# Four-direction selective scan with attention: row sets, direction joints, job loads and score spread changed

## The chip, the cores and the metric

The kernel runs on one core of one Trainium2 chip. Its metric is the device time in microseconds (us) of one execution. The engines are called by their names or by those of the profile: TensorE (PE, its weight loads PEld), VectorE (DVE), ScalarE (ACT), GpSimd (POOL) and SyncE (SP), which here only issues DMA transfers.

## The reference, cut to what matters

Input x is (8, 96, 48, 48) in f32; each of the 8 batches has L = 48 * 48 = 2304 positions. Two residual layers follow each other, each behind a group norm.

```python
# layer 0: four scans over 192 channels (K = 4, N = 16 states, R = 12)
xx, z = split(in_proj_w @ x); z1 = gelu(z); xx = gelu(depthwise3x3(xx) + conv_b)
xs = stack([x_hw, x_wh, x_hw[::-1], x_wh[::-1]])        # four directions
dts, Bs, Cs = split(x_proj_w[k] @ xs[k])                # 12, 16, 16 rows each
delta = softplus(dt_w[k] @ dts + dt_b[k]); A = -exp(A_logs)
h = h * exp(delta_t * A) + (delta_t * u_t) * B_t        # for each channel and state, along L
y_t = sum over states of h * C_t;  ys = y + u * D
y = sum of the four directions in their own order; y = layernorm(y) * z1
x = x + out_proj_w @ y
# layer 1: attention over the positions, 8 heads of 12 channels
q, k, v = depthwise3x3(w_qkv @ x); q, k normalised to length 1
x = x + w_proj @ (softmax(q k^T / sqrt(12)) v)
```

## The kernel before, in words

**Batches.** A batch goes through a front (norm, projections, 3x3 convolution; its results u and the rows for dt, B and C go to device memory), then the scan phase, then the back (layer norm of y, gates, out projection, and q, k, v of the attention). The scan phase of batch b runs beside the attention of batch b - 1; the back of b holds the front of b + 2. Batch 0 has no attention beside it and the front of batch 1 instead; the attention of the last batch runs alone at the end. In order of time there are thus eight scan phases with a back behind each (`batches`, L446).

**Scan phase.** It has four directions (kk = 0 to 3), each of three stretches (q = 0 to 2, `stretches`, L464), each of 24 steps (t). One step handles 8 channels x 16 states, which fill 128 partitions, and one third (768) of the positions; three steps are one tile of 8 channels. What the engines do in step t, each in its own written order:

- SP: `load_delta` (L482), a 384 KB load that repeats 8 rows of delta over the 16 states, for the step five ahead (`LEAD` = 5, six buffers), once the scan of the step before has ended.
- ACT: exp(delta * A) in place (L1238); then the attention's work.
- PE: `broadcast_u` (L1797) spreads delta * u over the states into PSUM (L1803, L1804), two slots.
- DVE: `mult_b` (L1451, L1457) multiplies that by the B rows, then the scan itself, `scan_chunk` (L1460, L1478).
- POOL: multiplies the states by the C rows (L1016). VectorE's scan two steps on reuses the buffer, so it waits for this.
- PE: `sum_tile` (L1806, L1816) sums a tile over the states; DVE evacuates it to `y_acc` (`y_evacuate`, L1480, L1488 or L1490), two tiles behind the scan.

**B and C rows.** A direction needs three thirds of B rows and three of C rows, each a 384 KB load (`load_rep`, L504, L511). The tile `rep` has four slots for B and four for C, so three thirds of one direction and the first of the next fit. The next direction's first third is loaded at the start of the middle stretch (q = 1, both rows, ahead of its step 0); thirds 1 and 2 are loaded behind the last stretch, as soon as the old direction's last uses of their slots have ended (L763 and after). For the first direction of a batch, `enter` (L812) loads the B rows between the stores of the query and key parts, and the C rows once v is transposed.

**Joint of two directions.** After the 24 steps of q = 2, PE runs the last six quarter sums (L1980), DVE the last two evacuations (`directions`, L1538), and after odd directions SP waits for these and issues 16 stores of y (`directions`, L851). The next direction starts with no sums or evacuations in its first six steps.

**Jobs.** Three jobs per stretch (`JOBS`) make one third of delta and delta * u for the next direction (in the last direction for the next batch). SP loads a job's inputs (`load_job`, L548: `job_d`, `job_u`) at steps `LOAD_JOB` = 0, 5, 11 of the stretch; PE multiplies at steps `JOB_START` = 4, 9, 15 (`job`, L1841, L1845); ACT reads the result twice in that step (L1092, L1094) and takes exp and ln in the next; POOL works 3 to 8 steps after the start (`job_split`, L343); SP stores delta 6 and the bf16 parts 11 steps after it. `load_st` (L477) reads the parts back as the input of `broadcast_u`.

**Attention in a stretch.** 72 score matmuls (L1896) go through a ring of two PSUM banks (`SCAN_RING`), shared with the jobs' matmuls, the denominators (step 3) and the projection (step 8). ACT takes the exp of each (L1251), and four matmuls with v (L1828) follow each four scores. `step_scores` (L88) gives three scores to each step; in the first stretch of a batch, where queries and keys are only just stored, it starts at step 6 with four a step (`LATE`). POOL divides at step 5 and adds the residual at step 16.

**Order.** Every engine's stream is written out in the order of t; there is no planner. SP's queue is one order too: whatever waits there holds back the loads behind it, the delta loads among them.

## Time and profile before

| what | value |
|---|---|
| time, median of 3 runs | 10107.55 us (10105.56 to 10118.18) |
| the profiled execution, span from first to last instruction | 10102.8 us |
| busy: PE, DVE | 7866.5 us (78%), 7322.5 us (72%) |
| busy: ACT, POOL | 6466.3 us (64%), 6076.6 us (60%) |
| q1, SP's DMA queue | 1520.71 MB, 48.2% of 16 engines' span |
| read from and written to device memory | 1270.29 MB, 252.44 MB |

The profile is of one execution, and durations in this document come from it; its span stands beside the runs' times because what lies around the span is not profiled. Busy times say how long an engine worked, not what held the others up: stages with different limits are added in them. So the windows view is used below: start and end, length, then the busy time of PE, PEld, DVE, ACT and POOL with their instructions, the granted TensorE clock as a share of full speed, the DMA engines' share and rate. Beside it stand the timeline of one engine (start, us, instruction, operands; a row's last bracket is the idle time before it and what ended that) and the view of the waits.

### The profile page before, as it was taken

How to read it: one execution, taken by the hardware profiler on the slowest of the kernel's cores; microseconds unless marked ns; L12 is line 12 of the kernel's file. 1: busy time of each engine (PE TensorE's matmuls, PEld its weight loads, DVE VectorE, ACT ScalarE, POOL GpSimd, SP SyncE). 2: the span in 40 equal slices, each digit the busy share in tenths (PEclk: the TensorE clock that was granted, in tenths of full speed). 3: DMA queues.
4: the chain of work that ended last, by engine and by line, in shares of the span. 5: the costliest groups of instructions: out<-in, count | busy, mean ns of one | idle time of the engine just before them, and what ended most of it. 6: DMA issues, size and time to landing. Idle time of an engine off the chain costs nothing.

```text
span 10102.8 us, 176447 instructions
## 1 busy us (share of the span) xinstructions
PE 7866.5 (78%) x54736; PEld 2569.1 (25%) x54736; DVE 7322.5 (72%) x6576; ACT 6466.3 (64%) x11830; POOL 6076.6 (60%) x4450
## 2 busy tenths in 40 slices
PE   5576668888788887888778887888878884888768
PEld 2122222222222232222322222222222221222212
DVE  1788848886688866888488875888668895889620
ACT  2343348775577746777477764877468783777578
POOL 0677627774477735777267763877448783777310
PEclk7565579897898978998788987988789995989789
DMA  2556525654356625565256552565345652565300
GB/s 62 165 182 196 182 72 185 190 187 126 123 187 186 186 86 165 186 187 175 74 185 191 186 162 87 187 192 181 113 137 187 193 184 79 187 189 181 109 27 20
DMA packets 767149, 1534.77 MB, mean 152 GB/s; under 512 B 85304, under 2 KB 411428, under 8 KB 757232
## 3 DMA queue, kind: packets, MB, share of 16 engines
q1 hardware_dynamic: 761584, 1520.71, 48.2%
q8 instruction: 471, 7.72, 0.3%
q14 instruction: 486, 3.98, 0.1%
q10 hardware_dynamic: 4608, 2.36, 0.1%
HBM read 1270.29 MB, written 252.44 MB: 151 GB/s over the span
## 4 chain that ended last, share of the span: by engine, by line
PE 37%; issue 19%; DVE 14%; ACT 11%; DMA 9%; POOL 5%; SPq 4%; ACTq 1%; DVEq 0%; POOLq 0%
PE ps L1896 7%; DMA job_u<-u_scratch 6%; PE ps L1828 6%; PE ps L1762 5%; PE ps L1816 5%; ACT probs_buf L1251 4%; DVE rings L1478 4%; DVE ps L1457 3%; DVE job_buf L1478 3%; POOL hc_buf L1016 2%; PE ps L1803 2%; PE ps L1845 1%; PE ps L2012 1%; ACT rings L1238 1%; PE ps L2011 1%
## 5 line engine op out<-in xcount | busy, mean ns | idle before, releaser
L1251 ACT ACTIVATE probs_buf<-ps 128x384 f32<-128x384 f32 x6912 | 3151.0, 491 | 1168.1 <-PE ps L1896 1102.9
L1016 POOL TENSOR_TENSOR hc_buf<-rings,rep 128x768 f32<-128x768 f32 x1152 | 2094.0, 1818 | 1220.6 <-DVE rings L1478 794.6
L1896 PE MATMUL ps<-qp_buf,kp_buf 108*128 108x384 bf16 x6912 | 2282.3, 351 | 616.4 <-ACT probs_buf L1251 283.2
L1016 POOL TENSOR_TENSOR hc_buf<-job_buf,rep 128x768 f32<-128x768 f32 x1152 | 2094.8, 1818 | 979.1 <-DVE job_buf L1478 970.1
L1457 DVE TENSOR_TENSOR ps<-ps,rep 128x768 f32<-128x768 f32 x2304 | 2175.9, 944 | 506.6 <-PE ps L1804 383.3
L1828 PE MATMUL ps<-probs_buf,v_buf 128*13 128x384 f32 x13824 | 1571.1, 529 | 75.0 <-DVE att_buf L1496 43.9
L1816 PE MATMUL ps<-hc_buf,sum_states 128*32 128x144 f32 x24576 | 1496.8, 331 | 145.0 <-POOL hc_buf L1016 111.3
L1803 PE MATMUL ps<-st_buf,pick_channel 96*128 96x512 bf16 x2304 | 1005.5, 436 | 588.4 <-DVE rings L1478 231.0
L1478 DVE TENSOR_TENSOR_SCAN job_buf<-rings,ps 128x768 f32<-128x768 f32 x768 | 1368.4, 1782 | 100.5 <-ACT rings L1238 55.2
L1896 PEld LDWEIGHTS ps<-qp_buf,kp_buf 108*128 108x128 bf16 x6912 | 648.5, 97 | 3087.2 <-ACT probs_buf L1251 2132.5
L1238 ACT ACTIVATE st_buf<-st_buf,a_cols 128x768 f32<-128x768 f32 x1152 | 1062.2, 927 | 88.0 <-DMA st_buf<-delta_scratch 87.8
L1238 ACT ACTIVATE rings<-rings,a_cols 128x768 f32<-128x768 f32 x1152 | 1065.9, 927 | 79.8 <-DMA rings<-delta_scratch 79.7
L1816 PEld LDWEIGHTS ps<-hc_buf,sum_states 128*32 128x32 f32 x24576 | 565.7, 118 | 1033.6 <-issue 926.6
L1478 DVE TENSOR_TENSOR_SCAN rings<-st_buf,job_buf,ps 128x768 f32<-128x768 f32 x384 | 696.2, 1813 | 79.8 <-POOL hc_buf L1016 28.5
L1478 DVE TENSOR_TENSOR_SCAN rings<-rings,job_buf,ps 128x768 f32<-128x768 f32 x384 | 696.1, 1813 | 53.4 <-ACT rings L1238 4.0
L1478 DVE TENSOR_TENSOR_SCAN job_buf<-st_buf,rings,ps 128x768 f32<-128x768 f32 x384 | 695.4, 1811 | 43.2 <-POOL hc_buf L1016 2.2
L1804 PE MATMUL ps<-st_buf,pick_channel 96*128 96x256 bf16 x2304 | 701.0, 304 | 0.0
L1478 DVE TENSOR_TENSOR_SCAN rings<-st_buf,ps 128x768 f32<-128x768 f32 x384 | 672.7, 1752 | 34.8 <-ACT st_buf L1238 20.8
L339 POOL TENSOR_TENSOR rep<-rep,job_buf 96x1152 f32<-96x1152 f32 x128 | 333.3, 2623 | 461.4 <-ACT job_buf L323 461.4
L1092 ACT ACTIVATE job_buf<-ps,dt_bias_a 128x384 f32<-128x384 f32 x192 | 111.3, 580 | 554.0 <-PE ps L1845 553.8
L1803 PEld LDWEIGHTS ps<-st_buf,pick_channel 96*128 96x128 bf16 x2304 | 231.9, 101 | 896.3 <-DVE rings L1478 304.2
L1845 PE MATMUL ps<-job_d,dt_proj_a 12*128 12x384 f32 x384 | 212.7, 639 | 243.4 <-DMA job_u<-u_scratch 243.4
(196 smaller groups left out, 7851.1 us busy)
## 6 DMA issues: line engine op xcount, KB each, us to landing
st_buf<-delta_scratch SPq DMA_DIRECT2D x1152, 384.0 KB
rings<-delta_scratch SPq DMA_DIRECT2D x1152, 384.0 KB
part_scratch<-job_buf SPq DMA_DIRECT2D x1152, 72.0 KB, 3.2
st_buf<-part_scratch SPq DMA_DIRECT2D x192, 432.0 KB, 6.9
rep<-xd_scratch SPq DMA_DIRECT2D x192, 384.0 KB
job_u<-u_scratch SPq DMA_DIRECT2D x192, 192.0 KB
delta_scratch<-job_buf SPq DMA_DIRECT2D x192, 192.0 KB, 4.8
qp_buf<-qk_scratch SPq DMA_DIRECT2D x864, 36.0 KB
```

The lines of the kernel that those rows point to most:

```text
L339: pool.tensor_tensor(dst, dst, tmp[i % 3], ALU.add).then_inc(s["tap_added"], 1)
L1016: pool.tensor_tensor(hc[tile % 2][:, chunk(kk, v)], h_ring[t % 2], rep_third(1, kk, v), ALU.mult).then_inc(s["hc_ready"], 1)
L1238: act.activation(da_ring[t % RD], da_ring[t % RD], ACT.Exp, scale=a_cols[:, bass.ds(q * (2 * TG) + (k * NG * TG + t // SPT), 1)])\
L1251: act.activation(probs[(m % 2) * HG + h], bank(slots["score", p]), ACT.Exp, scale=SCALE)\
L1457: dve.tensor_tensor(u_slot(t), u_slot(t), rep_third(0, kk, t % SPT), ALU.mult)\
L1478: dve.tensor_tensor_scan(o, d0, d1, init, ALU.mult, ALU.add).then_inc(s["h_ready"], 1)
L1762: ins = pe.matmul(square(bank(2 + i, p)), conv_w[i][:, tap * p:(tap + 1) * p], window(pads[i][:, :], tap, 8), start=(tap == 0), stop=(tap ...
L1803: pe.matmul(u_slot(t, 0, 512), pick(t), src[:, 0:512], start=True, stop=True)
L1804: pe.matmul(u_slot(t, 512, SC), pick(t), src[:, 512:SC], start=True, stop=True).then_inc(s["ubc"], 1)
L1816: ins = pe.matmul(ps[32 * j:32 * j + 32, BANK_Y, 0:YP], sum_states[:, 32 * i:32 * i + 32], hc[T % 2][:, col:col + YP], start=(i == 0), sto ...
L1828: ins = pe.matmul(ps[32 * h:32 * h + 13, BANK_PV, 0:PC], v_cols[:, m * HEADS + hg * HG + h, :], probs[(m % 2) * HG + h], start=(m == 0), s ...
L1896: pe.matmul(bank(slots["score", p]), k_parts[:, h, m * 128:(m + 1) * 128], q_ring[:, (kk * NS + q) % 2, h, :], start=True, stop=True).then ...
```

## The change

Rows: `rep` grows from 8 to 12 slots, two full sets of three B and three C thirds, used by turns; the six loads of the next direction stand one by one at steps 4, 7, 10, 13, 16, 19 of the middle stretch; those of a batch's first direction are issued in the back, once the gates are used (`before_enter`). Directions: the last sums, evacuations and y stores of a direction move into the first steps of the next; the load of the second group of parts moves to its step 2; y's stores get a semaphore for each third. Jobs: the first job's load moves to step 20 of the stretch before (`load_next_job`), the others to steps 2 and 9, and the jobs start at 2, 7, 13. Scores: two in a job's step and the one behind it, four in steps 17 to 22, three elsewhere; the first stretch of a batch keeps its four a step.

```diff
+SCORES_AT = tuple(itertools.accumulate((0, 3, 3, 2, 2, 3, 3, 3, 2, 2, 3, 3, 3, 3, 2, 2, 3, 3, 4, 4, 4, 4, 4, 4, 3)))
+REP_STEPS = (4, 7, 10, 13, 16, 19)
+ST_STEP = 2
-LOAD_JOB = (0, 5, 11)
-JOB_START = (4, 9, 15)
+LOAD_JOB = (20, 2, 9)
+JOB_START = (2, 7, 13)
...
-    return range(PER_STEP * t, PER_STEP * (t + 1))
+    return range(SCORES_AT[t], SCORES_AT[t + 1])
...
-        rep = sb("rep", [128, 2 * (SPT + 1) * SC])
+        rep = sb("rep", [128, 4 * L])
...
-            slot = j * (SPT + 1) + (i - kk) % (SPT + 1)
+            slot = ((kk + 1) % 2 * 2 + j) * SPT + i
...
+            def load_next_job(b, kk, q, more):
+                if q + 1 == NS:
+                    if kk + 1 == K and not more:
+                        return
+                    b, kk, q = (b, kk + 1, 0) if kk + 1 < K else (b + 1, 0, 0)
+                else:
+                    q = q + 1
+                if kk + 1 < K:
+                    load_job(b, b * K + kk + 1, KS_ORDER[kk + 1], q, 0)
+                elif more:
+                    load_job(b + 1, (b + 1) * K, KS_ORDER[0], q, 0)
...
-                if same and q == 1:
-                    if kk:
-                        sp.wait_ge(s["hc_ready"], kidx * DSTEPS)
-                    load_rep(b, kk + 1, 0)
+                if same and q == 1 and kk:
+                    sp.wait_ge(s["hc_ready"], kidx * DSTEPS)
+                    apart(sp)
+                if q == 1 and kk == 0 and ab is not None:
+                    sp.wait_ge(s["v_tr"], (ab + 1) * 5)
+                    apart(sp)
...
-                    if prep and t in LOAD_JOB:
+                    if prep and t in LOAD_JOB[1:]:
                         load_job(nb, kidx + 1, nk, q, LOAD_JOB.index(t))
+                    if t == LOAD_JOB[0]:
+                        load_next_job(b, kk, q, more)
...
+                    if kk == 2 and q == 0 and 5 <= t < 9:
+                        sp.wait_ge(s["y_ev"], kidx * NT)
+                        store_y(1, NS - 1, 4 * (t - 5), 4 * (t - 4))
...
+                    if same and q == 1 and t in REP_STEPS:
+                        third, j = divmod(REP_STEPS.index(t), 2)
+                        load_rep(b, kk + 1, third, (j,))
+                    if q == 0 and kk and t == ST_STEP:
+                        sp.wait_ge(s["ubc"], kidx * DSTEPS)
+                        load_st(kk, 1)
...
-                elif same:
-                    sp.wait_ge(s["ubc"], (kidx + 1) * DSTEPS)
-                    load_st(kk + 1, 1)
-                    for c in range(1, SPT):
-                        sp.wait_ge(s["hc_ready"], (kidx + 1) * DSTEPS - (SPT - c))
-                        load_rep(b, kk + 1, c)
...
             def before_enter(b, fb):
+                sp.wait_ge(s["g_ready"], b * NPC)
+                apart(sp)
+                for i in range(SPT):
+                    load_rep(b, 0, i)
...
-                    if kk % 2:
-                        sp.wait_ge(s["y_ev"], (kidx + 1) * NT)
-                        store_y(kk, NS - 1, 0, 8 if kk + 1 == K else 16)
+                sp.wait_ge(s["y_ev"], (b + 1) * K * NT)
+                store_y(K - 1, NS - 1, 0, 8)
...
-                        if kk == 2 and first and t == 2 * SPT:
-                            dve.wait_ge(s["y_stored"], b * (2 * NS * 256) + NS * 256)
+                        if kk == 2 and t == 2 * SPT:
+                            dve.wait_ge(y_stored[q], b * 512 + 256)
...
+                            if first and T < 0:
+                                y_evacuate(kidx - 1, NS - 1, T + 2 * TG, (kk - 1) % 2)
...
                     elif not first:
                         sum_tile(kidx, q - 1, T + 2 * TG, i)
+                    elif kk:
+                        sum_tile(kidx - 1, NS - 1, T + 2 * TG, i)
...
-    nc = bacc.Bacc("TRN2", target_bir_lowering=False, num_devices=1)
+    nc = bacc.Bacc("TRN2", target_bir_lowering=False, num_devices=1, dynamic_dma_scratch_size=1024)
```

Left out above: the stores of the parts in `enter` now follow each other without row loads between them, the waits of the first two steps of a direction in the other engines are dropped only where a batch starts, the load of the last keys' third moves three steps into the next stretch, and the jobs at the very start of the program load a little earlier.

## Rows read from the trace of the kernel before

**Rows 1.** The page, first line: the profiled span.
```profile
span 10102.8 us, 176447 instructions
```
**Rows 2.** Windows: us, busy (count) by engine, granted clock, DMA share, GB/s; scan phases.
```profile
3875.10:4785.20 910.10, 757.50 (x6336) 235.10 (x6336) 785.76 (x681) 694.43 (x1324) 703.20 (x524) 0.90 0.59 186
...
8574.30:9469.70 895.40, 746.98 (x6312) 225.47 (x6312) 785.74 (x681) 678.98 (x1288) 663.87 (x471) 0.91 0.57 181
sum 7258.70, PE 5914.72 PEld 1843.52 DVE 6290.90 ACT 5200.77 POOL 5580.66; mean PE 739.34 PEld 230.44 DVE 786.36 ACT 650.10 POOL 697.58
```
**Rows 3.** Windows, batch 3, its twelve stretches in order, three for each direction.
```profile
3875.10:3959.90 84.80, 60.71 (x492) 18.54 (x496) 65.64 (x56) 52.93 (x106) 55.80 (x41) 0.80 0.63 199
3959.90:4032.50 72.60, 63.18 (x545) 19.56 (x537) 65.40 (x59) 59.66 (x115) 58.68 (x45) 0.95 0.60 186
4032.50:4107.60 75.10, 62.37 (x559) 20.48 (x559) 65.78 (x60) 57.41 (x110) 60.67 (x46) 0.93 0.58 178
4107.60:4181.70 74.10, 63.59 (x509) 19.57 (x505) 65.39 (x57) 59.30 (x114) 57.21 (x43) 0.91 0.60 191
4181.70:4258.00 76.30, 64.51 (x533) 19.53 (x532) 65.59 (x58) 58.63 (x112) 58.97 (x45) 0.89 0.59 188
4258.00:4333.90 75.90, 63.84 (x556) 20.44 (x559) 65.81 (x59) 57.43 (x110) 60.76 (x46) 0.90 0.64 197
4333.90:4418.40 84.50, 64.41 (x513) 19.75 (x505) 65.41 (x56) 59.26 (x114) 57.13 (x43) 0.87 0.59 185
4418.40:4491.20 72.80, 62.68 (x533) 19.32 (x532) 65.43 (x58) 58.57 (x112) 58.91 (x45) 0.93 0.60 188
4491.20:4566.10 74.90, 62.66 (x556) 20.34 (x559) 65.94 (x60) 57.51 (x110) 60.78 (x46) 0.92 0.60 182
4566.10:4646.10 80.00, 67.98 (x513) 19.92 (x505) 65.72 (x57) 59.44 (x114) 57.21 (x43) 0.84 0.58 184
4646.10:4714.50 68.40, 60.33 (x532) 18.93 (x532) 65.21 (x59) 58.37 (x112) 59.02 (x45) 0.98 0.61 195
4714.50:4786.00 71.50, 61.23 (x516) 18.73 (x515) 65.24 (x58) 55.91 (x107) 58.79 (x45) 0.90 0.49 151
```
**Rows 4.** Windows, direction 3: batch 7 middle (no jobs); batch 0 first, middle.
```profile
9336.20:9403.60 67.40, 58.84 (x525) 17.77 (x524) 65.11 (x58) 53.41 (x100) 45.66 (x27) 0.97 0.52 169
...
1001.70:1074.40 72.70, 39.71 (x280) 12.39 (x280) 65.02 (x55) 26.20 (x35) 55.13 (x41) 0.52 0.59 194
1074.40:1141.60 67.20, 42.36 (x312) 13.61 (x312) 64.90 (x58) 26.56 (x36) 56.96 (x43) 0.50 0.60 195
```
**Rows 5.** Timeline of VectorE, batch 3, joint of directions 1 and 2.
```profile
4332.13 0.31 DVE L1488 TENSOR_TENSOR y_acc<-ps,y_acc 128x144 f32<-128x144 f32 x1 [4.03 <-PE ps L1816]
...
4340.99 0.97 DVE L1457 TENSOR_TENSOR ps<-ps,rep 128x768 f32<-128x768 f32 x1 [5.31 <-DMA rep<-xd_scratch]
```
**Rows 6.** Timeline of VectorE, first steps of batch 3's scan phase.
```profile
3886.28 1.81 DVE L1478 TENSOR_TENSOR_SCAN rings<-st_buf,job_buf,ps 128x768 f32<-128x768 f32 x1 [4.06 <-POOL hc_buf L1016]
...
3904.21 0.31 DVE L1490 COPY y_acc<-ps 128x144 f32<-128x144 f32 x1 [6.47 <-PE ps L1816]
```
**Rows 7.** Waits in batch 3's scan phase: us in total, times, longest.
```profile
PE ps L1845 <- DMA job_u<-u_scratch: 24.0, 7, 8.3
...
PE ps L1896 <- DMA kp_buf<-qk_scratch: 6.6, 1, 6.6
```
**Rows 8.** Timeline of TensorE, batch 3, before and after a job's wait.
```profile
4189.08 0.84 PE L1828 MATMUL ps<-probs_buf,v_buf 128*13 128x384 f32 x8
...
4198.11 1.48 PE L1828 MATMUL ps<-probs_buf,v_buf 128*13 128x384 f32 x8
```
**Rows 9.** Windows, batch 3: transfers queued at a joint; first stretch, late steps.
```profile
4340.00:4346.00 6.00, 3.44 (x13) 1.20 (x14) 4.17 (x5) 1.31 (x2) 1.79 (x1) 0.50 0.51 202
...
3943.00:3959.90 16.90, 16.25 (x152) 5.10 (x148) 16.26 (x15) 14.81 (x31) 15.70 (x13) 1.00 0.62 208
3933.00:3943.00 10.00, 8.86 (x79) 2.85 (x83) 8.54 (x9) 9.28 (x20) 7.60 (x7) 1.00 0.62 216
```

More of the change, by code:

```diff
@@ L270, in build @@
         ks_loaded = [sem(f"ks_loaded{i}") for i in range(SPT)]
+        y_stored = [sem(f"y_stored{i}") for i in range(NS)]
         def piece(c):
@@ L757, in stretch @@
                     load_st(kk, 2 * q + 3)
[L758 to L765 removed]
+                elif not same and more:
                     store_job(kidx + 1, 0, NS - 1, 2)
[L767 to L768 removed]
             def store_part(b, o, r):
@@ L882, in back @@
                     front_step(fb, 0, 19)
-                sp.wait_ge(s["y_stored"], (b + 1) * (2 * NS * 256))
-                apart(sp)
+                for q in range(NS):
+                    sp.wait_ge(y_stored[q], (b + 1) * 512)
+                    apart(sp)
                 sp.dma_start(y[0], y_dram[0, 0:DA, :]).then_inc(s["y_loaded"], 16)
@@ L1011, in stretch @@
                                 pool.wait_ge(rep_loaded[1][v], 16 * (kidx + 1))
-                            if v == 0 and not (first and tile < 2):
+                            if v == 0 and not (first and kk == 0 and tile < 2):
                                 pool.wait_ge(s["hc_used"], kidx * (NG * TG) + q * (2 * TG) + (tile - 1))
@@ L1464, in scan_chunk @@
                 dve.wait_ge(s["da_ready"], X + 1)
-                if not (first and t < 2):
+                if not (first and kk == 0 and t < 2):
                     dve.wait_ge(s["hc_ready"], X - 1)
-                if not (first and t == 0):
+                if not (first and kk == 0 and t == 0):
                     dve.wait_ge(s["h_ready"], X)
@@ L1799, in broadcast_u @@
                 X = kidx * DSTEPS + q * BODY + t
-                if not (first and t < 2):
+                if not (first and kk == 0 and t < 2):
                     pe.wait_ge(s["h_ready"], X - 1)
@@ L1979, in directions @@
                     stretches(pe, lambda q, first: stretch(b, kk, q, first, ab, more))
[L1980 to L1981 removed]
+                for n in range(8 * TG - 6, 8 * TG):
+                    sum_tile(b * K + K - 1, NS - 1, n // 4, n % 4)
                 last_leftover(ab, fb)
```

51 lines of the change are left out of this document (24 added, 27 removed).

## The prediction, made before the result was known

> **What bounds the kernel now.** I read the page first for the span [rows 1]. Then I cut the span into the eight scan phases, one per batch, with busy times by window: together they hold 7258.7 us, and batch 3, with attention beside it, takes 910.1 us [rows 2]; the seven batches ahead of the last average 909.0 (7258.7 less 895.4, over 7). The back stage between phases and the attention of the last batch hold the rest; the change touches them only at their edges.
>
> Next I cut one batch into its twelve stretches of 24 scan steps [rows 3]. VectorE is busy 65.2 to 65.9 us in every one of them, whether the stretch lasts 68.4 or 84.8 us. So VectorE's work is fixed, and what differs is waiting. How fast can a stretch be? Two rows answer: attention without jobs takes 67.4 us, jobs without attention 67.2 us [rows 4], which is 2.8 us a step. Attention and jobs together reached 68.4 us once [rows 3]. Twelve stretches at 67.4 us would be 809 us, so some 100 us a batch are waits.
>
> Where they lie is told by the order of instructions. At the joint of two directions VectorE waits 4.0 us for the last state sums, then 5.3 us in the second step for B rows that were only loaded at the end of the old direction [rows 5]. In the first stretch of a batch it waits 4.1 us for GpSimd, which has no C rows yet, and 6.5 us for state sums [rows 6], which TensorE issues only after it has waited 6.6 us for the first keys [rows 7]. In the middle stretch TensorE stands still up to 8.3 us for a job's inputs, 24.0 us per batch in seven waits [rows 7]. Afterwards TensorE runs at half clock: eight value matmuls take 1.48 us instead of 0.84 us [rows 8]. Transfers are never far from full either: 0.57 to 0.64 of the engines' time, 178 to 199 GB/s [rows 3].
>
> **The change part by part.** Step 1, directions joined. The two sums and evacuations no longer stand between directions, and all six row loads are there. Before, VectorE idles 4.0 and 5.3 us at the shown joint [rows 5]. What is late next is an ordinary boundary between two stretches; the 68.4 us stretch begins with one, and its whole excess over 67.4 us is 1.0 us [rows 3, 4]. The y stores of direction 1 no longer hold SP back at the joint; they go to steps 5 to 8 of the next direction, where the y evacuations they wait for are two steps old. VectorE's new wait per third of y is for stores issued a whole stretch earlier or, for the last third, two stretches earlier: nothing. Bounds for all this: the gain is at least the 4.0 us of one drain per joint, at most the whole excess of the stretch behind the joint (84.5 - 67.4 = 17.1 us in direction 2 [rows 3, 4]).
>
> Step 2, job 0 loaded at step 20 of the stretch before instead of step 0 of its own, needed at step 2 instead of 4: six steps ahead instead of four. The new wait on SP is for GpSimd's "times_u" of the old job 2, due at step 17; behind it stand the delta loads, five steps ahead, so a wait of a few us is covered. I take the 24.0 us [rows 7] as mostly gone. Bounds: 0 to 24 us of TensorE time, and up to as much again through its slow clock.
>
> Step 3, scores and jobs apart. A job adds two ACT reads of the ring and two f32 matmuls to a step; the change takes one score out of each of these six steps and puts six steps of four scores at 17 to 22. Are four scores a step free? The first stretch has them already: its last six steps take 16.9 us, 2.82 each, clock 1.00 [rows 9]. With a job on top, three steps take 10.0 us, 3.3 each [rows 9]; the change keeps these apart except in that first stretch. The 71.5 us stretch, which has jobs and no row loads, against 67.4 us without jobs [rows 3, 4] gives the bound: 0 to 4.1 us a stretch. I take 2.
>
> Step 4, six row loads in the middle stretch instead of two (the other four were at the joint). They run on the same queue as the delta loads, in order. In a window where rows and deltas were queued up, the queue moved 202 GB/s at a share of 0.51 [rows 9], so a load of 384 KB costs 1.9 us. The four that come add 1.57 MB. The middle stretches move 186 x 72.6 = 13.5, 188 x 76.3 = 14.3 and 188 x 72.8 = 13.7 MB now [rows 3]. At the highest rate that I see over some steps, 216 GB/s [rows 9], they would take 69.8, 73.5 and 70.7 us; at the 195 GB/s of the 68.4 us stretch 77.3, 81.6 and 78.3 us. I take the first, as 195 GB/s was hardly a limit in a stretch that lies 1.0 us above one without jobs, and keep both.
>
> The Trainium skill (DMA: Bandwidth & Descriptors, section on why a DMA increments its semaphore by 16) says that a load uses only as many of the 16 engines as divide the slowest dimension of its access pattern. Delta and row loads have 8 there, and the 0.51 agrees. By that rule one set of eight engines carries nearly all of this and is close to full in every stretch; that is the second rival below.
>
> Step 5, batch start. The first direction's B and C rows are loaded in the back stage, once the gates are done, instead of between the stores of the query and key parts. So GpSimd's 4.1 us go, the parts land earlier, and the key wait of 6.6 us should shrink [rows 6, 7]. Four scores a step with two jobs on top remain. I take 84.8 to 75 us; bounds 72 (both waits gone and no new one) and 82. The loads in the back stage are hidden there: nothing waits for them. The other load orders at the very start, the smaller scratch and the spread scores in the last batch's attention I put at 0, within 5 us either way.
>
> **The sum.** A batch of attention, stretch by stretch: direction 0: 75, 70, 69; direction 1: 69, 73.5, 69; direction 2: 69, 71, 69; direction 3: 69, 68.4, 69.5. Here 69 is 67.4 plus a small rest of step 3. Together 842.4 us against 910.1: 68 us gained. Six such batches: 406 us. Batch 7 has no jobs in its last direction (67.4 each): 635.5 + 202 = 837.5 against 895.4 [rows 2], 58 us. Batch 0 has no attention; its front work at half clock stays. It gains three drains of 4.0 us [rows 5] and the excess behind them (72.7 - 67.2 = 5.5 us at the last one [rows 4], estimated alike at the other two): some 29 us, taken as 30. In all 494 us off 10102.8: 9609. The median of the runs is 4.8 us above the profiled span, which I leave as it is: 9614, so **9610 us**.
>
> **Rivals.** A, the jobs still wait: joints go, but TensorE and ScalarE still block each other through the two-slot ring, so an ordinary stretch stays at 71.5 us [rows 3]. Speaks for it that this stretch has no row loads; against it the 68.4 us one. Nine of the twelve take 2.5 us more: 22 a batch, 165 in all: 9775 us.
>
> B, transfers become the bound in the middle: 77.3, 81.6, 78.3 instead of 70, 73.5, 71: 22.7 us a batch, 159 in all: 9770 us. For: shares of 0.6 everywhere. Against: 208 and 216 GB/s over 17 and 10 us [rows 9]. In the extreme, transfers are already the bound of the whole scan, at 186 GB/s [rows 2]; the bytes don't change, so the time wouldn't: about 10100 us. The stretch with 195 GB/s in 68.4 us speaks against that. It is also the way in which the change would not do what it says: every wait removed comes back as a wait for deltas.
>
> C, slower: the six four-score steps run at half clock. They follow steps with fewer scores, in which TensorE has less to do. Busy time is 16.25 us in six such steps at full clock [rows 9], 2.7 a step; times 1.48/0.84 [rows 8] it is 4.8, 2 us above the step. Six steps in eleven stretches: 129 us a batch, against 68 gained, so 10510 us. It decides from 1.03 us a step on (68/66). Against: the granted clock is 1.00 in the steps that have four scores now [rows 9], and jobs themselves keep TensorE busy.
>
> D, better: row loads hidden, ordinary stretches at 68, first at 72: 820 a batch, 90 x 6 + 75 + 45 = 660 us: 9450 us.
>
> **How the numbers follow.** Forecast 0.50 (9540 to 9700 us), A or B or both in part 0.32 (9700 to 9900), D 0.10, the extreme of B 0.04, C 0.04. The range 9440 to 9800 us leaves out the worst third of A with B, the extreme of B, and C. This kernel's measurement can tell about 0.2%, 20 us, from no change. Faster: 0.92; the same: 0.04; slower: 0.04.
>
> **What would show it.** Step 1: no idle of 4 us on VectorE before the first step of a direction, and no wait for row loads in its first steps. Step 2: TensorE's waits for job inputs in a batch under 8 us instead of 24. Step 3: steps 17 to 22 at 2.8 us with clock near 1.00; ordinary stretches at 68 to 70 us. Step 4: middle stretches at 70 to 74 us and over 205 GB/s; if they stay above 76 us, with ScalarE waiting for deltas, B is right. Step 5: first stretch at 72 to 78 us, GpSimd not waiting for rows. The forecast is wrong if phases of batches 1 to 6 stay above 870 us, or if the back stages grow by more than a few us.

## The result and the profile after

The changed kernel takes 9750.9 us (median of 4 runs, 9742.6 to 9771.4) against 10106.6 us of the kernel before on the same chip: a ratio of 0.9645, 95% interval 0.9625 to 0.9664. The forecast was 9610 us, its range 9440 to 9800; the likeliest case's own range, 9540 to 9700, was missed, and the time lies in the band that the prediction gave to rivals A and B (9700 to 9900, chance 0.32). The profiled execution has this span (before: [rows 1]):

```profile
span 9740.8 us, 176695 instructions
```

The scan phases by window, for batches 0, 3 and 7 and the sum of all eight (columns as in [rows 2]):

```profile
262.90:1110.40 847.50, 638.62 (x4000) 216.37 (x4000) 784.16 (x680) 358.54 (x491) 697.58 (x520) 0.56 0.60 196
...
3712.40:4573.10 860.70, 765.97 (x6336) 232.94 (x6336) 785.41 (x681) 688.66 (x1326) 702.30 (x525) 0.90 0.61 194
...
8256.30:9108.00 851.70, 746.38 (x6312) 223.90 (x6312) 784.07 (x681) 671.41 (x1290) 662.22 (x471) 0.91 0.58 187
sum 6884.80, PE 5985.54 PEld 1834.41 DVE 6279.06 ACT 5160.04 POOL 5573.65; mean PE 748.19 PEld 229.30 DVE 784.88 ACT 645.00 POOL 696.71
```

VectorE's busy time is what it was (785.41 us in batch 3, before 785.76 [rows 2]); only waits went. The span's 362.0 us split like this, each measured from the first scan of a phase to the end of its last:

| part | forecast, us gained | measured |
|---|---|---|
| phases 1 to 6, with attention | 406 | 278.5 |
| phase 7 | 58 | 43.8 |
| phase 0 | 30 | 51.9 |
| start, up to the first scan | 0 | 45.4 |
| seven backs between phases | 0 | -57.8 |
| the end, last batch's attention | 0 | 0.3 |

Two parts were forecast at nothing and are as large as a phase's gain. That they nearly cancel is luck: with batch 0's surplus they net to 9.5 us, so the 142 us that are missing are those of phases 1 to 7. The twelve stretches of batch 3 (answering [rows 3]):

```profile
3712.40:3791.40 79.00, 63.30 (x492) 18.99 (x496) 65.56 (x56) 54.71 (x108) 56.21 (x42) 0.79 0.61 184
3791.40:3861.70 70.30, 64.42 (x545) 19.67 (x537) 65.21 (x58) 58.47 (x114) 58.70 (x45) 0.93 0.61 203
3861.70:3932.60 70.90, 64.48 (x533) 19.39 (x532) 65.52 (x58) 58.37 (x112) 59.11 (x45) 0.90 0.59 186
3932.60:4002.70 70.10, 63.68 (x531) 19.36 (x531) 65.71 (x58) 56.97 (x112) 58.57 (x45) 0.90 0.61 193
4002.70:4074.90 72.20, 64.56 (x533) 19.79 (x533) 65.57 (x58) 57.70 (x112) 58.81 (x45) 0.91 0.62 209
4074.90:4147.10 72.20, 62.89 (x530) 19.40 (x530) 65.59 (x59) 57.46 (x110) 58.86 (x45) 0.91 0.62 201
4147.10:4221.90 74.80, 66.94 (x536) 20.07 (x534) 65.83 (x58) 58.51 (x113) 58.78 (x45) 0.86 0.63 204
4221.90:4291.50 69.60, 63.33 (x534) 19.19 (x533) 65.20 (x58) 57.75 (x112) 58.79 (x45) 0.93 0.62 208
4291.50:4362.50 71.00, 64.36 (x533) 19.73 (x532) 65.49 (x59) 58.19 (x112) 58.81 (x45) 0.90 0.58 182
4362.50:4434.30 71.80, 63.46 (x531) 19.30 (x531) 65.61 (x58) 57.35 (x112) 58.83 (x45) 0.90 0.63 203
4434.30:4504.50 70.20, 64.07 (x533) 19.45 (x532) 65.72 (x58) 57.86 (x113) 58.93 (x45) 0.90 0.61 192
4504.50:4573.00 68.50, 60.47 (x517) 18.60 (x516) 64.29 (x57) 55.34 (x108) 57.90 (x44) 0.93 0.54 160
```

The middle stretches (70.3, 72.2, 69.6) are as forecast (70, 73.5, 71). The ordinary ones, forecast at 69, lie at 70.1 to 72.2, and the one behind the joint of directions 1 and 2 at 74.8; the first is 79.0, not 75.

VectorE at that joint (answering [rows 5]): the next direction's first scan begins with no wait ahead of it, and the B rows are there. The first wait is in step 2, for state sums:

```profile
4146.84 0.30 DVE L1510 TENSOR_TENSOR y_acc<-ps,y_acc 128x144 f32<-128x144 f32 x1
4147.06 1.75 DVE L1500 TENSOR_TENSOR_SCAN rings<-st_buf,ps 128x768 f32<-128x768 f32 x1
...
4157.91 0.31 DVE L1510 TENSOR_TENSOR y_acc<-ps,y_acc 128x144 f32<-128x144 f32 x1 [2.24 <-PE ps L1844]
```

VectorE at the start of batch 3 (answering [rows 6]): GpSimd's 4.06 us are 0.53, the 6.47 us are 3.11, and a new 3.10 us for the spread of u stands behind them.

```profile
3718.35 1.81 DVE L1500 TENSOR_TENSOR_SCAN rings<-st_buf,job_buf,ps 128x768 f32<-128x768 f32 x1 [0.53 <-POOL hc_buf L1038]
...
3732.48 0.31 DVE L1512 COPY y_acc<-ps 128x144 f32<-128x144 f32 x1 [3.11 <-PE ps L1844]
...
3740.62 0.97 DVE L1479 TENSOR_TENSOR ps<-ps,rep 128x768 f32<-128x768 f32 x1 [3.10 <-PE ps L1832]
```

Waits in batch 3's phase (answering [rows 7]): job inputs from 24.0 to 8.0 us, keys from 6.6 to 4.0.

```profile
PE ps L1877 <- DMA job_u<-u_scratch: 8.0, 4, 2.2
...
PE ps L1924 <- DMA kp_buf<-qk_scratch: 4.0, 1, 4.0
```

Steps 1 to 3 and 17 to 22 (four scores each) of direction 3's middle stretch by window, then TensorE around that stretch's first job (answering [rows 9] and [rows 8]). The six late steps take 2.80 us each at full clock. In step 1 and 2, around the job, the granted clock is 0.61 and 0.83, and eight value matmuls take 1.48 us; in the step behind them it is 1.00, and they take 0.84.

```profile
4437.30:4440.10 2.80, 2.66 (x20) 0.54 (x18) 2.68 (x3) 2.01 (x6) 1.58 (x2) 0.61 0.61 141
4440.10:4443.60 3.50, 3.46 (x30) 0.94 (x22) 2.87 (x3) 1.53 (x3) 2.52 (x2) 0.83 0.75 173
4443.60:4446.40 2.80, 1.62 (x13) 0.43 (x12) 2.67 (x4) 2.72 (x7) 1.17 (x2) 1.00 0.72 185
4482.20:4499.00 16.80, 16.24 (x153) 5.27 (x156) 16.27 (x15) 14.87 (x31) 16.37 (x14) 1.00 0.59 189
```

```profile
4436.95 0.91 PE L1873 MATMUL ps<-job_d,dt_proj_a 12*128 12x384 f32 x2
...
4439.43 1.48 PE L1856 MATMUL ps<-probs_buf,v_buf 128*13 128x384 f32 x8
...
4443.63 0.84 PE L1856 MATMUL ps<-probs_buf,v_buf 128*13 128x384 f32 x8
```

### The profile page after: what moved, and what is told of

It reads as the page before. It is cut to its first block, busy times and chain, and to the rows that moved or that the text cites. A ratio compares the mean times of both kernels' runs of the same rounds, so it can differ in the third digit from the quotient of the medians.

```text
span 9740.8 us, 176695 instructions
## 1 busy us (share of the span) xinstructions
PE 7944.9 (82%) x54736; PEld 2565.6 (26%) x54736; DVE 7310.0 (75%) x6576; ACT 6412.8 (66%) x11830; POOL 6059.2 (62%) x4450
## 4 chain that ended last, share of the span: by engine, by line
PE 36%; DVE 21%; issue 19%; ACT 8%; DMA 7%; POOL 4%; SPq 4%; ACTq 1%; DVEq 0%; POOLq 0%
PE ps L1924 6%; DVE rings L1500 6%; PE ps L1856 6%; DVE ps L1479 5%; PE ps L1844 5%; DVE job_buf L1500 5%; PE ps L1790 5%; ACT probs_buf L1273 3%; PE ps L1831 2%; DMA job_u<-u_scratch 2%; POOL hc_buf L1038 2%; PE ps L2042 1%; PE ps L2041 1%; DMA st_buf<-delta_scratch 1%; PE ps L2072 1%
## 5 line engine op out<-in xcount | busy, mean ns | idle before, releaser
L1273 ACT ACTIVATE probs_buf<-ps 128x384 f32<-128x384 f32 x6912 | 3113.3, 490 | 851.1 <-PE ps L1924 796.0
L1924 PE MATMUL ps<-qp_buf,kp_buf 108*128 108x384 bf16 x6912 | 2217.3, 348 | 547.4 <-ACT probs_buf L1273 220.5
L1844 PE MATMUL ps<-hc_buf,sum_states 128*32 128x144 f32 x24576 | 1538.4, 335 | 43.5 <-DVE y_acc L1510 33.5
L1009 POOL TENSOR_TENSOR att_buf<-att_buf 128x384 f32<-128x384 f32 x96 | 95.9, 999 | 445.8 <-ACT att_buf L1287 445.8
L1649 DVE TENSOR_SCALAR y_acc<-ps 96x1152 f32<-96x1152 f32 x32 | 43.3, 1354 | 433.8 <-PE ps L2086 433.8
```

What stands on the lines that cost most here:

```text
L1273: act.activation(probs[(m % 2) * HG + h], bank(slots["score", p]), ACT.Exp, scale=SCALE)\
L1844: ins = pe.matmul(ps[32 * j:32 * j + 32, BANK_Y, 0:YP], sum_states[:, 32 * i:32 * i + 32], hc[T % 2][:, col:col + YP], start=(i == 0), sto ...
L1924: pe.matmul(bank(slots["score", p]), k_parts[:, h, m * 128:(m + 1) * 128], q_ring[:, (kk * NS + q) % 2, h, :], start=True, stop=True).then ...
```

## The experiments

All are edits of the changed kernel (9750.9 us), each timed beside the kernel before. The table sums up each, in us: behind the times stand the first scan, and phases and backs as worked out from the first and last scans of each phase in its trace. The kernel before read 10106.6 to 10115.1 us (medians) beside them, so a difference of two medians can be off by some us; the ratios are free of that.

```
                         median   ratio [95%]              first scan  phase 0  mean of 1-6  sum of 7 backs
changed                  9750.9   0.9645 [0.9625, 0.9664]  262.9       847.5    864.2        1960.4
e1 even scores           9999.0   0.9900 [0.9884, 0.9916]  260.5       847.9    902.9        1961.0
e2 old slots, even       9796.6   0.9692 [0.9680, 0.9705]  263.6       868.5    868.9        1961.2
e3 rows early in back    9667.8   0.9568 [0.9556, 0.9581]  262.4       849.5    862.4        1889.4
e4 old start             9786.9   0.9689 [0.9676, 0.9702]  307.5       853.5    861.5        1957.7
e5 own-stretch loads     9816.2   0.9706 [0.9687, 0.9724]  262.7       874.1    873.8        1967.8
e6 spread on old slots   9622.2   0.9519 [0.9497, 0.9541]  259.1       867.0    845.5        1965.8
e7 thin y stores         9702.2   0.9600 [0.9578, 0.9622]  263.5       851.8    856.7        1960.1
e8 rows at the joint     9865.1   0.9739 [0.9717, 0.9761]  264.3       864.5    879.8        1960.3
e9 job 0 apart           10108.7  0.9988 [0.9978, 0.9998]  263.6       881.2    916.8        1959.6
e10 combined             9514.7   0.9404 [0.9392, 0.9417]  263.5       865.0    840.3        1886.7
e11 jobs 0 and 2 apart   9761.4   0.9657 [0.9644, 0.9670]  262.0       863.2    859.9        1966.2
e12 combined, late y     9530.9   0.9418 [0.9402, 0.9434]  263.2       867.8    845.2        1892.7
```

The second table holds mean step lengths (start of one scan to the start of the next, us; phases 1 to 6, all stretches but the first). A step without a wait takes 2.74 to 2.80. J, D and P mark steps with a job, the denominators and the projection.

```
step                      2      3      4      5      7      8      10     13     14     15
changed   J 2, 7, 13      4.70 J 2.73 D 2.80   3.31   2.84 J 3.43 P 2.80   3.27 J 3.44   2.74
e1        J 2, 7, 13      4.91 J 3.45 D 2.84   3.10   4.17 J 4.73 P 2.80   3.00 J 3.65   2.74
e2        J 4, 9, 15      2.95   2.74 D 4.27 J 3.52   2.80   3.37 P 3.22   2.80   3.16   3.04 J
e6        J 4, 9, 15      2.81   2.74 D 2.81 J 3.24   2.82   2.85 P 2.80   2.80   4.26   2.75 J
e9        J 4, 7, 13      2.80   2.74 D 3.61 J 3.09   2.82 J 4.31 P 2.80   6.68 J 4.74   2.73
e11       J 4, 7, 15      2.85   2.74 D 3.47 J 3.29   2.83 J 4.32 P 2.80   2.80   3.41   3.02 J
e10       J 4, 9, 15      2.97   2.74 D 2.85 J 3.15   2.81   2.89 P 2.80   2.80   3.53   2.75 J
```

**Scores and job slots (e1, e2, e6).** My theory was at first that the two-score steps starve TensorE, the rival that they do what they are for.

```diff
-SCORES_AT = tuple(itertools.accumulate((0, 3, 3, 2, 2, 3, 3, 3, 2, 2, 3, 3, 3, 3, 2, 2, 3, 3, 4, 4, 4, 4, 4, 4, 3)))
+SCORES_AT = tuple(range(0, 73, 3))
```

> Edit: the changed kernel with three scores in every step again; job slots 2, 7, 13, early job loads, rows and joints stay. Theory A (the spread costs what it saves): in the two-score steps TensorE runs out of work, its granted clock falls to half for some 4 us around steps 2 and 5 of nearly every stretch, and those steps take 4.3 to 5.4 and 3.3 us instead of 2.8. With even scores these losses shrink, a phase with attention falls from about 861 to 846-852 us, and the time from 9751 to about 9640-9690 us. Rival B (the spread does what it is for): a job and three scores in one step block each other in the ring, ordinary stretches go from 70-71 to 71.5-73 us, phases to 875-885 us, time 9840-9900 us. Rival N: neither, within 20 us of 9751; then the loss at step 2 belongs to the place of the job or to the boundary.

9999.0 us: my theory falls. With even scores 248 us are lost, more than the rival's 150. Step 2 hardly changes (4.91), but steps 3, 7 and 8 become long. VectorE's waits in batch 3 for the spread of u, which stands behind the job in TensorE's stream, are 40.1 us (first row, e1), against 24.3 in the changed kernel (second):

```profile
DVE ps L1479 <- PE ps L1832: 40.1, 34, 3.1
```

```profile
DVE ps L1479 <- PE ps L1832: 24.3, 24, 3.1
```

Next the jobs went back to their old steps, scores still even:

```diff
-LOAD_JOB = (20, 2, 9)
-JOB_START = (2, 7, 13)
+LOAD_JOB = (22, 4, 11)
+JOB_START = (4, 9, 15)
```

> Edit: as the one before (even scores), and the jobs start at steps 4, 9, 15 as before the change, their inputs still loaded ahead (job 0 at step 22 of the stretch before, the others at 4 and 11). Theory A2: it is the job at step 2, beside the denominators at step 3 and the first scores of a stretch, that makes step 2 take 4.3 to 5.4 us; with the old slots steps 2 and 3 return to about 2.8 to 3.1 us, 1.5 us a stretch less, phases 843-850 us, time 9620-9680 us. Rival B: only the spread of the scores matters, so this is as the run with even scores, within 20 us. Rival C: the job that now starts at step 15 is finished too late for the load of step 22 and the store behind it, SP holds the delta loads at the end of a stretch, and the time is 30 to 100 us above the run with even scores.

9796.6 us, 202 us below e1: A2 holds for its place (step 2 at 2.95), its time fell short, since the job costs 1.5 us in step 4 instead. What moving the slots alone costs (with the scores even) is thus 202 us; the spread wins back 248. So the old slots with a spread put around them should be better than both:

```diff
+SCORES_AT = tuple(itertools.accumulate((0, 3, 3, 3, 2, 2, 2, 3, 3, 2, 2, 2, 3, 3, 3, 3, 3, 3, 4, 4, 4, 4, 4, 4, 3)))
+LOAD_JOB = (22, 4, 11)
+JOB_START = (4, 9, 15)
```

> Edit: the changed kernel with the jobs at 4, 9, 15 (loads at 22, 4, 11) and the two-score steps put around them: 3, 4, 5 and 8, 9, 10, four scores in 17 to 22. The denominators (step 3) and the projection (step 8), which also use the ring, then stand in two-score steps too. Theory A: each step with another user of the ring and three scores costs 0.4 to 1.9 us; with old slots and even scores steps 4, 5, 8, 10 lose 1.6, 0.8, 0.6 and 0.4 us a stretch; spread around them they lose under half, 1.7 us a stretch less, 12 x 7 x 1.7 = 140 us below the run with old slots: about 9650 us, under the changed kernel. Rival B: a job's own step costs its 1.6 us whatever stands beside it (it is 1.8 us in the changed kernel with two scores there): 9740-9790 us.

9622.2 us, 129 us below the changed kernel: theory A, and rival B is out, as the job's own step 4 takes 2.81. The spread is worth 174 us on the old slots (e2 to e6); the slots of the change with their spread cost 129 us more than the old slots with theirs (e6 to changed). New is 4.26 in step 14, a step ahead of the third job. It is 6.05 to 8.21 in direction 1's last two stretches and direction 2's first, which all hold stores of y, and at most 3.98 in the others. (Direction 3's last two hold such stores too and lose almost nothing, 3.12 and 2.81; why was not tried.) TensorE's waits for job inputs in batch 3 of e6:

```profile
PE ps L1877 <- DMA job_u<-u_scratch: 14.4, 4, 5.2
```


**The first job by itself (e9, e11).**

```diff
+SCORES_AT = tuple(itertools.accumulate((0, 3, 3, 3, 3, 2, 2, 3, 2, 2, 3, 3, 3, 3, 2, 2, 3, 3, 4, 4, 4, 4, 4, 4, 3)))
+LOAD_JOB = (22, 2, 9)
+JOB_START = (4, 7, 13)
```

> Edit: the changed kernel with the first job at step 4 instead of 2 (its load at 22 instead of 20; two-score steps 4, 5, 7, 8, 13, 14); the other two jobs stay at 7 and 13. Theory A3: what costs 1.9 us at step 2 of every stretch is the first job right ahead of the denominators of step 3, which use the same two-slot ring; apart from them step 2 goes to 2.8 us and step 4 stays under 3.0: 11 x 1.9 us in seven batches, about 145 us, 9600-9630 us. Rival B3: the first job's cost moves with it to step 4 (as it lay at step 4 before the change, 6.2 us with late loads, 4.3 us with even scores): within 30 us of 9751; then the six two-score steps 3 to 5 and 8 to 10 did it by their number.

10108.7 us, 358 above the changed kernel, which neither theory had. The table parts the effects: step 2 is 2.80, as A3 said; step 4, which A3 put under 3.0, takes 3.61, step 8 goes from 3.43 to 4.31, and step 13 takes 6.68. ScalarE's first read of the third job waits there for GpSimd to free one of the two job buffers (batch 3; no such row in the changed kernel), and TensorE's next scores wait for ScalarE:

```profile
PE ps L1924 <- ACT job_buf L1116: 88.5, 35, 6.2
ACT job_buf L1114 <- POOL job_buf L380: 52.9, 11, 5.1
```

In the changed kernel the first job is eleven steps ahead of the third, here nine. So my edit brought its own stall, and the third job was moved too:

```diff
+SCORES_AT = tuple(itertools.accumulate((0, 3, 3, 3, 3, 2, 2, 3, 2, 2, 3, 3, 3, 3, 3, 3, 2, 2, 4, 4, 4, 4, 4, 4, 3)))
+LOAD_JOB = (22, 2, 11)
+JOB_START = (4, 7, 15)
```

> Edit: as the run with the first job alone at step 4 (10108.7 us), and the third job two steps later too: jobs at 4, 7, 15 (loads 22, 2, 11; two-score steps 4, 5, 7, 8, 15, 16). In that run ScalarE waited 4.8 us a time in step 13 for GpSimd to free one of two job buffers, nine steps behind the first job's start; here it is eleven again. Theory A3: with that gone the first job stands apart from the denominators at a price of 0.8 us in step 4 instead of 1.9 in step 2; step 13 back at 2.74, step 15 or 14 up to 1.5 dearer behind y stores, steps 7 and 8 as in that run (1.6): phases 850-858 us, time 9650-9730 us. Rival B3: step 13's wait was not the buffers but the crowding of jobs at 4 and 7 (three steps apart); ScalarE and GpSimd stay behind through steps 8 to 15, phases over 875 us, time over 9830 us.

9761.4 us: the wait is gone (step 13 at 2.80), so it was the buffers and B3 falls. But the time is 30 us above A3's range: phases 1 to 6 are 4 us shorter each than the changed kernel's, phase 0 is 16 longer, and step 8, with the second job at 7 and the projection, takes 4.32 instead of 3.43. Taking the first job off the denominators saves 1.9 us in step 2 and gives it back in steps 4 to 8. Only e6 loses almost nothing there: its first two jobs stand at 4 and 9, and the denominators' and the projection's steps have two scores too. How much of that is the second job's place and how much the two scores in the denominators' and projection's steps, no run here tells apart.

**Early loads (e5).** As e2, with the inputs loaded in the job's own stretch; stands for rows, joints and batch start alone.

```diff
-LOAD_JOB = (20, 2, 9)
-JOB_START = (2, 7, 13)
+LOAD_JOB = (0, 5, 11)
+JOB_START = (4, 9, 15)
...
-                    if prep and t in LOAD_JOB[1:]:
+                    if prep and t in LOAD_JOB:
...
-                    if t == LOAD_JOB[0]:
-                        load_next_job(b, kk, q, more)
...
-                    load_job(0, 1, KS_ORDER[1], 0, 0)
```

> Edit: rows and joints alone: even scores, jobs at steps 4, 9, 15, and all three jobs' inputs loaded in their own stretch at 0, 5, 11, as before the change. Stands against the run with old slots and early loads (9796.6 us). Theory L (what early loading is worth): TensorE's waits for job inputs come back, up to 24 us a batch before the change; by the mean step lengths of the kernel before, step 4 alone took 1.5 to 4 us more in middle stretches and behind joints; 15 to 25 us a batch, time 9900-9980 us. Rival M: the waits were caused by the rows and the drain at the joints and are gone without early loading: within 20 us of 9797.

9816.2 us, 19.6 above e2, with intervals that overlap: rival M. Step 4 takes 4.68 instead of 4.27. With the rows and drains gone from the joints, a load four steps ahead came nearly in time. TensorE's waits for job inputs in batch 3 of e5 are 6.1 us (before the change 24.0 [rows 7]):

```profile
PE ps L1870 <- DMA job_u<-u_scratch: 3.8, 3, 2.7
PE ps L1874 <- DMA job_u<-u_scratch: 2.3, 1, 2.3
```

And e5, which has neither spread nor new slots nor early loads, is 298 us below the kernel before (10114.1 us beside it), of the changed kernel's 356: rows, joints and the starts of batches and of the program give most of the gain.

**Rows in the middle stretch (e8).**

```diff
-                    if same and q == 1 and t in REP_STEPS:
+                    if same and q == 1 and t in REP_STEPS[:2]:
...
+                elif same:
+                    for c in range(1, SPT):
+                        load_rep(b, kk + 1, c)
```

> Edit: the changed kernel with only the first third of the next direction's rows loaded in the middle stretch (steps 4 and 7); thirds 1 and 2 are loaded behind the last stretch again, into the full second set. Theory J: the wait for B rows in the first two steps of a direction comes back, 5 to 9 us at each of three joints, less up to 2.5 us in each of three middle stretches that have four loads fewer: 8 batches x 3 x (3 to 6.5) = 70 to 155 us: 9820-9905 us. Rival K: the loads at the end of the last stretch have over 5 us until their step and the delta loads are five steps ahead, so the joints stay under 2 us of idle time: within 20 us of 9751, and the gain of this change's joints was the drain alone.

9865.1 us: theory J, 114 us. VectorE in batch 3, second step of direction 2:

```profile
4202.63 0.97 DVE L1482 TENSOR_TENSOR ps<-ps,rep 128x768 f32<-128x768 f32 x1 [7.15 <-DMA rep<-xd_scratch]
```

By stretch, phases 1 to 6: the three stretches behind joints go from 69.9, 76.6 and 70.9 to 73.0, 85.9 and 76.5 us, 18.0 together, while the middle ones ahead of them gain 0.4, 0.2 and 0.0. Four row loads more in a middle stretch thus cost next to nothing.

**Backs and start (e3, e4).** A new function holds the wait for the gates and the six loads; the back calls it behind the front's first chunk (where a back holds no front, the loads stay):

```diff
-            def front_chunks(fb):
+            def front_chunks(fb, rows_of=None):
...
+                    if c == 1 and rows_of is not None:
+                        first_rows(rows_of)
...
-                    front_chunks(fb)
+                    front_chunks(fb, b + 1)
```

> Edit: the changed kernel with the six B and C row loads of a batch's first direction issued after the front's first chunk in the back instead of right ahead of the parts and the odd stores. Theory R: the six loads (2.3 MB, about 11 us of the queue at 202 GB/s) delay the stores of the odd projections and y_acc's evacuations by 5 to 13 us; moved ahead, the seven backs shrink by 5 to 10 us each (they grew by 54 us together), time 9680-9720 us, phases as they are. Rival S: the loads only move the delay to the front's chunk stores, which the convolution waits for: backs within 2 us of the changed kernel's, time within 20 us of 9751.

9667.8 us: theory R, and more, 83 us; the backs are 71 us shorter. In the changed kernel's back ahead of batch 3, ScalarE waits 11.3 us for the store of odd projections to empty one of three stages; VectorE's last norm, behind it, waits 17.18 us (5.15 in the kernel before, same place). In e3's back ahead of batch 3 ScalarE has no such wait. The rows of the changed kernel:

```profile
ACT y_acc L1234 <- DMA xd_scratch<-y_acc: 11.3, 1, 11.3
```

```profile
3685.35 1.35 DVE L1649 TENSOR_SCALAR y_acc<-ps 96x1152 f32<-96x1152 f32 x1 [17.18 <-PE ps L2086]
```

And the view by line and form over the whole program (busy, mean ns, idle ahead), kernel before, changed kernel, e3: 369.4, 433.8, 367.4 us of idle time.

```profile
L1621 DVE TENSOR_SCALAR y_acc<-ps 96x1152 f32<-96x1152 f32 x32 | 43.3, 1354 | 369.4 <-PE ps L2056 369.4
```

```profile
L1649 DVE TENSOR_SCALAR y_acc<-ps 96x1152 f32<-96x1152 f32 x32 | 43.3, 1354 | 433.8 <-PE ps L2086 433.8
```

```profile
L1656 DVE TENSOR_SCALAR y_acc<-ps 96x1152 f32<-96x1152 f32 x32 | 43.3, 1354 | 367.4 <-PE ps L2093 367.4
```

For the start, the load order of the first jobs was undone:

```diff
-                    load_job(0, 0, KS_ORDER[0], q, 0)
-                    load_job(0, 0, KS_ORDER[0], q, 1)
-                    store_delta(0, 0, q, 0)
-                    load_job(0, 0, KS_ORDER[0], q, 2)
-                    store_job(0, 0, q, 0)
-                    for j in range(1, JOBS):
+                    for j in range(JOBS):
+                        load_job(0, 0, KS_ORDER[0], q, j)
                         store_delta(0, 0, q, j)
```

> Edit: the changed kernel with the load order of the very first jobs undone (a job's three loads and stores one after the other, ahead of the first scan). Theory T: the first scan starts 45 us earlier in the changed kernel (262.9 against 308.3 us) because the first nine jobs' loads run ahead of the stores that wait for them; undone, the first scan starts at 300-310 us and the time is 9790-9800 us. Rival U: the earlier start comes from the rows' slots or the smaller scratch, and the first scan stays at 263-270 us, time within 20 us of 9751.

9786.9 us, 36 longer: theory T. The first scan in the changed kernel, then, 45 us later, in e4:

```profile
262.89 1.75 DVE L1500 TENSOR_TENSOR_SCAN rings<-st_buf,ps 128x768 f32<-128x768 f32 x1
```

```profile
307.50 1.75 DVE L1496 TENSOR_TENSOR_SCAN rings<-st_buf,ps 128x768 f32<-128x768 f32 x1
```

**The y stores (e7).**

```diff
-                    if kk % 2 and q and 5 <= t < 9:
+                    if kk % 2 and q and 5 <= t < 21:
...
-                        store_y(kk, q - 1, 4 * (t - 5), 4 * (t - 4))
+                        store_y(kk, q - 1, t - 5, t - 4)
...
-                    if kk == 2 and q == 0 and 5 <= t < 9:
+                    if kk == 2 and q == 0 and 5 <= t < 21:
...
-                        store_y(1, NS - 1, 4 * (t - 5), 4 * (t - 4))
+                        store_y(1, NS - 1, t - 5, t - 4)
```

> Edit: the changed kernel with the 16 y stores of a third issued one a step in steps 5 to 20 instead of four a step in 5 to 8. Theory Y: these stores keep SP for 12 us in a row and fill the queue just before the inputs of the third job are loaded (step 9), which come too late for its step 13: direction 2's first stretch loses 5 us at steps 13 and 14, direction 1's later ones about 2 each. Thinned, these go: 6 to 9 us a batch, 40-65 us, time 9690-9710 us. Rival Z: the bytes are the same and the queue is what is full: the waits move to other steps, time within 20 us of 9751.

SP in direction 2's first stretch of the changed kernel (batch 3; start, us, line, operands, count) spends 12.2 us on the sixteen stores, between delta loads; TensorE then waits for the third job's inputs. (In the other four stretches with such stores they take 5.8 to 6.9 us, means of phases 1 to 6; here the mean is 11.4.)

```profile
4163.40 3.19 SPq L524 DMA_DIRECT2D y_scratch<-y_acc  x4
...
4167.41 4.46 SPq L524 DMA_DIRECT2D y_scratch<-y_acc  x4
...
4172.63 2.33 SPq L524 DMA_DIRECT2D y_scratch<-y_acc  x4
...
4175.70 2.19 SPq L524 DMA_DIRECT2D y_scratch<-y_acc  x4
```

```profile
PE ps L1877 <- DMA job_u<-u_scratch: 2.2, 1, 2.2
```

Thinned: 9702.2 us, 48.7 less, theory Y. Direction 2's first stretch goes from 76.6 to 73.3 us (step 13 from 6.53 to 4.29): SP issues the last of the third job's loads 31.0 us after the stretch's start instead of 35.6 (means of phases 1 to 6). Direction 1's middle stretch goes from 72.4 to 70.2, but its last from 72.1 to 73.0. How much of the gain is SP's time and how much a less crowded queue behind it, no run tells apart.

**Together (e10, e12).** The edits of e6, e3 and e7 in one kernel:

> Edit: the run with jobs at 4, 9, 15 and the scores spread around them (9622 us), with the first rows moved ahead in the back (83 us less alone) and the y stores thinned (49 us less alone). Theory sum: the three places are different ones: 9622 - 83 - 49 = 9490 us, and down to 9440 us, since the late third job behind the y stores costs 1.5 us a stretch there at step 14. Rival O: the third job at 15 ends closer to the joint, and the thinned stores up to step 20 hold back the parts of its store: joints of 3 to 5 us, 9540-9580 us.

9514.7 us, 236 us below the changed kernel and the best of all. The plain sum of the three medians is 9490; of the three ratios 0.9397, against 0.9404 measured with an interval of 0.9392 to 0.9417. So the sum holds, though the joint that rival O spoke of is there too (below). Batch 3's phase:

```profile
3643.90:4483.70 839.80, 744.12 (x6336) 229.32 (x6336) 783.40 (x681) 686.64 (x1324) 703.43 (x524) 0.93 0.61 199
```

What is still lost in a phase lies above all in direction 1's last stretch (77.3 us, in e6 76.4) and at the joint behind it (4.8 us in batch 3, in the step at which the old direction ends and the one behind it), where TensorE waits for the parts (three waits in that phase), loaded at step 21 here, at 19 in the changed kernel:

```profile
PE ps L1838 <- DMA st_buf<-part_scratch: 6.4, 3, 3.6
```

The last try put the y stores behind the loads of the third job:

```diff
-                    if kk % 2 and q and 5 <= t < 21:
+                    if kk % 2 and q and 12 <= t < 20:
...
-                        store_y(kk, q - 1, t - 5, t - 4)
+                        store_y(kk, q - 1, 2 * (t - 12), 2 * (t - 11))
```

(and the same for direction 2's first stretch).

> Edit: the combined run (9514.7 us) with the y stores two a step in steps 12 to 19, behind the loads of the third job (step 11) instead of around them. Theory Y2: step 14, which still loses 0.75 us a stretch and 3 to 5 us in direction 1's last stretch, goes to 2.8; 5 to 8 us a batch: 9455-9480 us. Rival O2: two stores a step up to step 19 hold the parts of the second job (step 20), whose landing the joint waits for: the joint behind direction 1 grows from 4.8 to 7-9 us, time 9510-9540 us.

9530.9 us, not told apart from e10 by the intervals, but in O2's range and with its sign: that stretch grows to 81.0 us and batch 3's joint from 4.8 to 7.4. Theory Y2 falls: step 14 is 3.41 us (mean of phases 1 to 6) against 3.53.

## Why the prediction was right, and where it was not

The time came out inside the range, but 141 us above the forecast. Phases 1 to 7 gained 322 us instead of 464; what the start and batch 0 gave beyond the sum is by luck about what the backs took. Step 1 held. Step 4 came out, though not for its reason. Steps 2 and 3 left out what the jobs cost at their new places, and step 5 what stands behind the moved loads.

*Joints (step 1):* right. No drain, no row wait; the stretches behind the two joints that have no stores beside them take 69.9 and 70.9 us (means). e8 shows the part of the rows, 114 us; the drain was not undone by itself. That the y stores hide in steps 5 to 8 of direction 2 was wrong: that stretch gains 3.3 us a batch when all such stores are thinned (e7, 48.7 us in all; those of the odd directions stood in steps 5 to 8 before the change too).

*Early job loads (step 2):* the wait shrank as said, 24.0 to 8.0 us, but loading early is not needed for it: it is 6.1 us in e5, and early loading is worth 19.6 us in all. Rows and joints had brought it down. (With the rows back at the joint and the loads early, e8, it is 11.3 us, so early loads shield from them too.) And the prediction put the first job at step 2 at no price. There it stands beside the denominators, the second job beside the projection, and with jobs at 4, 9, 15 and the two-score steps around them the time is 129 us shorter (e6): the largest single miss. How much of that is the jobs' places and how much the places of the two-score steps was not told apart.

*Scores apart (step 3):* the sign was right. Two us a stretch are 154 us in 77 stretches (the first of each batch keeps its scores); the spread is worth 174 on the old slots and 248 on the slots of the change. Mis-sized was the "small rest", 1.6 us in the 69 (over 67.4): in batch 3 the six stretches put at 69 came to 70.1 to 72.2 us and, behind the joint of directions 1 and 2, 74.8; they hold 16.8 of the 19.2 us that its phase is over the terms of the sum. On the old slots (e6, means) four of the six take 67.8 to 69.2 us, about as forecast, so there it is the slots that cost the rest. The other two, direction 1's last (76.4) and direction 2's first (72.1), wait in step 14 and at the joint. (Those terms add up to 841.4, not to the 842.4 of the text, a slip of 1.0 us a batch.)

*Six row loads in the middle (step 4):* the lengths were right, by luck. They were worked out as the time that the bytes need at 216 GB/s, but with four loads fewer (e8) the same stretches take 70.4, 72.2 and 70.2 us, against 70.8, 72.4 and 70.2 (means): the bytes did not set them. The rate was 203 to 209 GB/s. ("Never far from full" passed over the last row of [rows 3], share 0.49 at 151 GB/s.)

*Batch start (step 5):* three misses. The first stretch took 79.0 us, not 75, inside its bounds of 72 to 82; in the mean it is 80.5, with the old slots 76.1 and 76.4 (e2, e6), and 79.3 with only the second job left at step 7 (e11), so this too is mostly the price of that job's place. "Hidden, nothing waits for them" was wrong for the loads in the back: the odd stores wait behind them on SP's queue, ScalarE for those, and e3 gets 83 us back. Six of the seven backs grew, by 5.7 to 14.2 us, so by the prediction's own last sign ("more than a few us") this step was wrong. The start orders, put at 0 within 5 us, brought the first scan 45 us forward; undone, the time is 36 us longer (e4). I had not read the start's timeline, nor what stands behind `before_enter` in the queue.

*Batch 0* gained 51.9 instead of 30 us. All runs with the first job at 4 (e2, e5, e6, e9 to e12) have 16 to 34 us more in phase 0 than the changed kernel: there the new slots seem to help. Why was not tried.

*Rivals.* A came close in time (9775) and in kind: what holds ordinary stretches is TensorE and ScalarE at the ring, and e6 frees it. B is out: middle stretches are short with six row loads, and within 0.4 us as long with two (e8), and e10 moves the same bytes in 839.8 us at 199 GB/s, so transfers were not the bound at 186 GB/s [rows 2]. By the rule of the Trainium skill (DMA: Bandwidth & Descriptors, on why a DMA increments its semaphore by 16) the delta and row loads use eight of the 16 engines. Whether that is so here, no run shows; these loads are 109 of the 152 MB in the last eleven stretches of batch 3, not the prediction's "nearly all". C is out: 16.80 us for six four-score steps at clock 1.00.

## What to carry to other kernels

When work is moved in a queue, list what stands behind its new place and which engine waits for that; "nothing waits for it" has to be read off the queue, not the data. When work shares a small ring, look at all its users step by step: here the jobs' places cost about as much (202 us) as a spread of the scores gained (174 to 248). Edits whose effects cancel in the total are seen only when the span is split by stage and each is undone alone.

## What the runs showed that was not expected

Sixteen stores of 36 KB, four a step, took 12.2 us of SP's time to issue in one stretch of a batch, about half of that in four others, and made a load behind them late; with one a step, the program takes 48.7 us less (e7). Two buffers for three jobs are enough eleven steps apart and cost 3.9 us a stretch nine steps apart (e9: 6.68 against 2.80 in step 13).
